# Order of A and Q on TensorE, and of hb_lo and y_lo on GpSimd, in a hypergraph layer pair

### What does this kernel compute?

```python
def hypergraph_conv(x, adj, W, b):
    H = (adj != 0)
    w = adj.reshape(N, -1)[:, :C]              # first row of adj
    xw = einsum('ncd,hd->nch', x, W)
    Dn = 1 / einsum('nce,ne->nc', H, w)        # 0 where the sum isn't > 0
    Be = 1 / H.sum(axis=1)
    m = Be[:, :, None] * einsum('nce,nch->neh', H, xw)
    return Dn[:, :, None] * einsum('nce,neh->nch', H, m) + b

h = layer_norm(relu(hypergraph_conv(x, adj, W1, b1)), gamma, beta)   # 256 -> 512
y = hypergraph_conv(h, adj, W2, b2)                                  # 512 -> 256
out = layernorm(x + y + x)
```

### What does the change do?

On TensorE `build_a` of graph j+1 moves ahead of `aggregate_y` of graph j-1, straight behind `hidden`. On GpSimd `hb_low` moves from the start of a slot to the slot before, between `edge_split` and `y_low`; in slot 0 it stands behind `y_low`.

```diff
@@ tensor, slot(m, j)
                     hidden(m, j, 0)
                     hidden(m, j, 1)
+                if known(m, j + 1):
+                    build_a(m, j + 1)
                 if known(m, j - 1):
                     if number(m, j) == 1:
                         pe.wait_ge(s_bw2, 1)
...
                         aggregate_y(m, j - 1)
                     else:
                         aggregate_last(m, j - 1)
-                if known(m, j + 1):
-                    build_a(m, j + 1)
                 if number(m, j) == 0:
                     transpose_w2()
                 if known(m, j):
@@ gpsimd, slot(m, j)
                 i = number(m, j)
                 if known(m, j + 1) and i != 0:
-                    hb_low(m, j + 1)
                     x_low(m, j + 1)
                 if known(m, j) and i != 0:
                     residual(m, j)
                 if known(m, j + 2) and i != 0:
                     hb_high(m, j + 2)
                     edge_split(m, j + 2)
+                    hb_low(m, j + 2)
                 if known(m, j):
                     y_low(m, j, 0)
                     if i != N - 1:
                         y_low(m, j, 1)
+                if i == 0:
+                    hb_low(m, j + 2)
```

### Where does the old version spend its time?

How to read it: one execution, slowest core, us unless ns; L and a number is a source line. 1 busy time by engine, 2 the same in 40 slices (tenths; PEclk the granted TensorE clock), 3 DMA queues, 4 the chain that set the end, 5 groups by cost and what they waited for, 6 DMA issues and landing times.

```text
span 345.4 us, 10541 instructions
## 1 busy us (share of the span) xinstructions
PE 334.9 (97%) x2868; PEld 331.8 (96%) x2868; DVE 320.9 (93%) x1088; ACT 250.0 (72%) x595; POOL 206.8 (60%) x257
## 2 busy tenths in 40 slices
PE   7998999999999999999999999999999999999992
PEld 6898999999999999999999999999999999999982
DVE  2878999999999999999999999999999999999885
ACT  5858667877777787777778777677877777787644
POOL 2346776555677655567765556776555677655420
PEclk9999999999999999999999999999999999999998
DMA  6513242232333223233322323332232333211002
GB/s 232 184 47 79 76 110 71 78 99 76 106 106 106 64 82 94 78 106 106 102 69 78 99 78 106 106 104 63 76 104 78 106 106 95 72 47 45 30 33 91
DMA packets 31584, 31.01 MB, mean 90 GB/s; under 512 B 17969, under 2 KB 18897, under 8 KB 31570
## 3 DMA queue, kind: packets, MB, share of 16 engines
q1 hardware_dynamic: 31426, 30.72, 30.1%
q10 hardware_dynamic: 144, 0.13, 0.1%
HBM read 18.52 MB, written 8.39 MB: 78 GB/s over the span
## 4 chain that ended last, share of the span: by engine, by line
PE 94%; DVE 2%; issue 1%; DMA 1%; ACT 1%; POOL 0%; DVEq 0%; POOLq 0%; ACTq 0%
PE ys L445 17%; PE zr L419 16%; PE ps L401 9%; PE ys L450 8%; PE zr L424 8%; PE qs L462 8%; PE zr L433 8%; PE aps L386 4%; PE aps L388 4%; PE ps L406 4%; PE qs L467 4%; DMA adj_in<-in_adj_dram 1%; PE ys L493 1%; POOL y_lo L1195 0%; PE qs L506 0%
## 5 line engine op out<-in xcount | busy, mean ns | idle before, releaser
L1202 POOL TENSOR_TENSOR hb_hi<-ht,edge_inv 128x512 fp32r<-128x512 f32 x30 | 31.2, 1041 | 106.1 <-DVE edge_inv L877 100.4
L1068 ACT ACTIVATE r<-v 128x512 f32<-128x512 f32 x64 | 40.4, 632 | 40.7 <-DVE v L654 40.7
L419 PE MATMUL zr<-w_hi,p_hi 128*128 128x256 f32 x256 | 64.6, 277 | 0.0
L419 PE MATMUL zr<-w_lo,p_hi 128*128 128x256 f32 x256 | 64.4, 276 | 0.0
L445 PE MATMUL ys<-w_hi,r_hi 128*128 128x256 f32 x256 | 61.4, 277 | 0.9 <-ACT r_hi L1073 0.5
L445 PE MATMUL ys<-w_lo,r_hi 128*128 128x256 f32 x256 | 61.3, 276 | 0.0
L1195 POOL TENSOR_TENSOR y_lo<-y,y_hi 128x256 fp32r<-128x256 f32 x63 | 46.9, 762 | 15.3 <-ACT y_hi L1062 15.1
L654 DVE SCALAR_TENSOR_TENSOR v<-zr,node_inv,b_all 128x512 f32<-128x512 f32 x64 | 47.7, 746 | 5.0 <-PE zr L424 4.8
L424 PE MATMUL zr<-w_hi,p_lo 128*128 128x256 f32 x256 | 50.1, 277 | 0.0
L1231 POOL TENSOR_TENSOR x_lo<-x_in,x_hi 128x512 fp32r<-128x512 f32 x32 | 46.5, 1454 | 5.3 <-DVE hb_lo L617 5.2
L445 PEld LDWEIGHTS ys<-w_hi,r_hi 128*128 128x128 f32 x256 | 48.2, 188 | 1.3 <-issue 1.3
(11 more groups left out here) (117 smaller groups left out, 987.2 us busy)
## 6 DMA issues: line engine op xcount, KB each, us to landing
adj_in<-in_adj_dram SPq DMA_DIRECT2D x32, 256.0 KB, 2.8
x_in<-in_x_dram SPq DMA_DIRECT2D x32, 256.0 KB, 2.6
out_dram<-out_sb SPq DMA_DIRECT2D x31, 256.0 KB, 2.0
w_in<-in_L_gnn_W_dram SPq DMA_DIRECT2D x2, 512.0 KB, 5.1
h_cols<-h SPq DMA_TRANSPOSE x30, 2.9
b_all<-in_L_gnn_b_dram SPq DMA_DIRECT2D x1, 256.0 KB, 6.6
beta_all<-in_L_gnn_beta_dram SPq DMA_DIRECT2D x1, 256.0 KB, 8.4
b_all<-in_L_gnn_b_dram SPq DMA_DIRECT2D x1, 128.0 KB, 8.1
```

The source lines that it names most:

```text
L419: pe.matmul(z_ps[t][:, cols], p_hi[:, k, at], w[:, k, cols], start=(k == 0 and w is w1_hi), stop=False)
L1068: act.activation(r[:, t, :], v[:, t, :], ACT.Relu).then_inc(r_tile, 1)
```

### What were the times without the change?

| what | value |
|---|---|
| time, median of 3 | 347.25 us |
| profiled execution, its own time | 347.18 us |
| profiled execution, span | 345.4 us |
| TensorE (PE) busy | 334.9 us (97%) |
| VectorE (DVE) busy | 320.9 us (93%) |
| ScalarE (ACT) busy | 250.0 us (72%) |
| GpSimd (POOL) busy | 206.8 us (60%) |
| 171 to 182 us: PE, DVE, POOL busy of 11.00 | 11.00, 10.73, 7.45 |
| 20 to 30 us: PE, DVE, POOL busy of 10.00 | 8.85, 7.26, 5.54 |
| PE waits: Q (L462) for y_hi, Q (L467) for y_lo | 0.6 us and 0.5 us, once each |
| PE waits: Y (L445) for r_hi | 0.5 us, once |
| granted TensorE clock | 0.996 of full speed |

### Faster or slower?

The kernel now needs 3.2% more time.

| | before | after |
|---|---|---|
| time, median of 6 | 347.34 us | 358.06 us (356.81 to 359.62) |
| ratio, 95% interval | | 1.032 (1.030 to 1.034) |
| span of the profiled execution | 345.4 us | 355.0 us |
| start of the transposes to the next slot's, mean of 29 slots | 10.10 us | 10.39 us |
| the same from slot 0 to slot 1 | 13.04 us | 14.40 us |

The forecast was 348.55 us; the loss is 10.7 us. 29 slots with 0.298 us each are 8.6 us of it, slot 1 adds 1.36 us. The profiled execution is the shortest of the six (356.81 us) and shows 9.6 us of the loss. The five longer ones have a lower granted clock, 0.988 to 0.993 on average against its 0.995.

The account below looks back on a forecast made before the run. The prediction took TensorE to bound the kernel, with the middle neutral, slot 1 costing 1.3 us and the tail keeping its order: 347.25 + 1.3 = 348.55 us, range 347.9 to 349.5.

Parts of the forecast that it names:

- A would find hb_lo and Q would find y_lo: Middle slots: A at 169.24 finds hb_lo and Q at about 170.2 finds y_lo, with 0.5 to 1 us to spare.
- Slot 1: In slot 1, A can't start before hb_lo, about 29.1, so the transposes start at about 31.55, not 30.21: +1.3 us.
- ScalarE takes a_hi only after the second relu, as before, so an earlier A isn't used: Middle slots: ScalarE's taking of a_hi stays behind the second relu, so moving A earlier brings no gain.
- The middle is neutral: Middle slots: no new wait and no gain from the new order, so no change in time.
- An order of the same matmuls that causes no wait costs or gains nothing there: Middle stretch: TensorE is busy 11.00 of 11.00 us, so reordering its matmuls without a wait changes nothing.
- The 0.3 us of idle time on VectorE: Risk: VectorE idles only some 0.3 us in 11; GpSimd's swap may slow its h or v; 0.05 us a slot gives 350.

### Why was the prediction wrong?

The main cause of the measured 10.7 us is a wait for a buffer, and it was in the code all along. A is taken over in two halves: ScalarE writes the high half a_hi (`a_high`), VectorE the low half a_lo (`split_a`). Both write into one of two buffers by turns, and the one for graph j+1 is the one that Q of graph j-1 reads:

```python
def a_high(m, j, t):
    wait(act, A_tile, tiles(m, j, t))
    if t == 0:
        wait(act, Q_done, ones_(m, j - 2))
    ...
```

With Q ahead of A this wait was always met. With A ahead of Q, a_hi can't be written before Q ends, 1.4 us behind A. Two kernels differ in this wait alone: 360.6 us with it, 351.0 without. Both have the change, but four buffers for a_hi and a_lo, a small copy on VectorE (of edge_w) moved out of GpSimd's way, and slot 1 in its old order.

In the changed kernel itself the trace shows three parts of the loss:

- the wait, about 0.19 of the 0.30 us that a middle slot is longer, some 5.6 us in 29 slots: P starts 0.13 us later behind the transposes, as it needs a_hi, and the matmuls that read r_lo (the low half of r, made by VectorE) wait 0.06 us;
- a wider spacing of the matmuls in Y and Z that wait for nothing, 0.11 us a slot, some 3 us;
- slot 1, 1.36 us.

Point by point:

- That A would find hb_lo and Q would find y_lo in the middle slots was right: TensorE's waits show neither there. GpSimd's part is needed for it: TensorE's part alone took 376.7 us and waits for hb_lo in every middle slot; GpSimd's part alone took 356.2 us, with Q waiting for y_lo.
- Slot 1 was right: 1.3 us were forecast, 1.36 us came (13.04 to 14.40 us from slot 0's transposes to slot 1's), by the wait for hb_lo that was named. With Q ahead of A in that slot alone (and four buffers, no wait for Q and most of hb_lo left out) it was back at 13.03 us.
- The step that failed is "ScalarE takes a_hi only after the second relu, as before, so an earlier A isn't used. The middle is neutral." The relu is one of the things that ScalarE stands behind. The other, Q of graph j-1, was left out; before the change it never showed, as no row of the waits named it. After it, ScalarE waits for Q 30 times, 26.9 us in all, and VectorE stands 18.8 us before a_lo. A slot took 10.39 us in place of 10.10.
- "An order of the same matmuls that causes no wait costs or gains nothing there" did not hold either. In the kernel of 351.0 us the wait is gone and no gap is left before A, yet slots took 10.21 us: Y and Z take about 0.11 us more a slot, some 3 us of the 4 that this kernel is still behind, and it is all spacing. The first tile of Y, 12 matmuls, before:

```profile
173.88 0.28 PE L445 MATMUL ys<-w_hi,r_hi 128*128 128x256 f32 x1
...
175.24 0.28 PE L445 MATMUL ys<-w_hi,r_hi 128*128 128x256 f32 x1
```

and in the kernel of 351.0 us:

```profile
164.42 0.28 PE L451 MATMUL ys<-w_hi,r_hi 128*128 128x256 f32 x1
...
165.84 0.28 PE L451 MATMUL ys<-w_hi,r_hi 128*128 128x256 f32 x1
```

These are 1.36 against 1.42 us, 0.113 against 0.118 us a matmul, at the same granted clock (1.00). The wider spacing came in every kernel that has A ahead of Q in the middle slots; with GpSimd's part alone Z kept 0.113 us. What chooses between the two spacings stays open.

- The 0.3 us of idle time on VectorE were named as a risk, for contention with GpSimd, at 0.05 us a slot. In the changed kernel the collisions cost VectorE less than before (8.7 us of lengthened operations from 60 to 320 us, against 16.8): h no longer ends with hb_lo, and the small copy of edge_w does instead (0.48 us in place of 0.15). They count once the wait is gone: with four buffers, and no wait for Q, the time was still 356.2 us (359.0 with four buffers and the wait), with A late by 1.9 us in sum behind that copy and the wider spacing as above. It fell to 351.0 us with the copy moved to where GpSimd idles and slot 1 in its old order.

How a wait of ScalarE reaches TensorE: in the slot shown, P started 0.95 us behind the transposes' start, as it needs a_hi, where it was 0.79. And VectorE, which was busy for 9.7 to 9.9 us of 10.1, now loses some 0.5 us a slot before a_lo and delivers r_lo late to Y.

### What carries over to other kernels?

Before an operation is moved ahead of another, list for its output's readers and writers which wait is met today only because of the order: with two buffers, the second user behind is the one that frees the buffer. Such a wait has no row in the trace of before; it has to be read from the code. And where two engines are near their limit, take a bound away and measure before believing its price: here taking the same wait away was worth 2.8 us or 9.6 us, by where one small copy stood. When matmul busy time says nothing, as here (97% before and after), compare the starts of one matmul from slot to slot, part by part.

### What did the runs show of the hardware?

- A small VectorE operation can last as long as a GpSimd operation beside it. In the change with four buffers for a_hi and a_lo and no wait for Q, `shift` of 128x2 took 1.00 us (0.15 elsewhere) and ended 0.02 us behind hb_lo, and the copy of edge_w, 128x4, took 0.74 us and ended 0.02 us behind y_lo. From 60 to 320 us, each of the 34 lengthened runs of these two and of h (128x512, float32 to bfloat16) in that kernel ended just behind a GpSimd operation: the small two 0.02 to 0.03 us, h 0.28 us. So did all 25 lengthened h before the change (0.76 to 1.22 us in place of 0.42). The Trainium skill says in "SBUF — State Buffer", section "SBUF: two separate sides", that VectorE and GpSimd share a pair of ports, which some of VectorE's operations need, and that one of the two engines holds it for its whole instruction while the other is blocked. The traces agree.
- The same matmuls (256 columns, each with its own weight load) follow each other at 0.113 or at 0.118 us at the same granted clock (1.00). Before the change all middle slots have 0.113 us in Y and Z. In the kernel of 351.0 us, whose loop is unrolled by four slots, Z has 0.113 us in two slots and 0.118 in the next two, over and over. The cause stays open.
- A stop of TensorE of 2.9 us in slot 1 sometimes costs more than itself. In the kernel with four buffers and no wait for Q, where hb_lo came at about 29 us, the granted clock behind the stop was (windows; us, PE busy, PEclk, DMA share, GB/s):

```profile
26.00:28.00 2.00, 0.43 (x4) 1.00 0.00 0
28.00:30.00 2.00, 0.67 (x3) 0.77 0.09 25
30.00:32.00 2.00, 2.00 (x11) 0.50 0.95 276
32.00:34.00 2.00, 2.00 (x19) 0.88 0.16 32
```

Half of full speed is 1.2 of 2.4 GHz. From the transposes of slot 0 to those of slot 1 it took 15.89 us, against 14.40 us in the changed kernel's profile, which has the same stop and no fall of the clock. It fell in three of the five profiled kernels with that stop. That fits the spread of the changed kernel's times, 2.8 us, where the kernel before has 0.6, and the lower mean clock of its longer runs (0.988 to 0.993, against 0.995 for the shortest), but where the clock fell in those runs was not shown.
